# Two expert layers of a hybrid network: rows gathered from a table in memory, at indices found by one-hot products

### What does this kernel compute?

```python
def _L2_ffn_ref(hidden_states, gate_weight, w1, w2):     # 16 experts, two for each token
    gate_logits = x @ gate_weight.T
    top_vals, top_idx = jax.lax.top_k(gate_logits, TOP_K)
    routing_w = jax.nn.softmax(top_vals, axis=-1)
    mask = jnp.any(top_idx[:, :, None] == jnp.arange(E)[None, None, :], axis=1)
    h = jax.nn.silu(jnp.einsum('td,efd->tef', x, w1))
    counts = jnp.sum(mask, axis=0)
    h_sum = jnp.einsum('tef,te->ef', h, mask.astype(h.dtype))
    h_mean = h_sum / jnp.maximum(counts, 1)[:, None].astype(h.dtype)
    y_mean = jnp.einsum('ef,edf->ed', h_mean, w2)
    out = jnp.einsum('tk,tkd->td', routing_w, y_mean[top_idx])
...
def _L3_ffn_ref(x, Ws, bs, W1, b1, W2, b2):               # 8 experts, one for each token
    logits = xt @ Ws + bs
    probs = jax.nn.softmax(logits, axis=-1)
    routes = jnp.argmax(probs, axis=-1)
...
        h = jax.nn.gelu(xt @ w1 + bb1, approximate=False)
        return h @ w2 + bb2
...
    t = t + _L2_ffn_ref(_ln_t(t), ...)
    t = t + _L3_attn_ref(_ln_t(t), ...)
    t = t + _L3_ffn_ref(_ln_t(t), ...)
```

### What does the change do?

`slots` is gone from both layers, and with it the zeros, the scatter of rows, and the block between routing and experts. In its place:

- A table in DRAM of 4097 rows, row 0 zero. SP writes each image's normalised rows to it inside `attend` and `attend_linear`, as they become ready (16 transfers of 128 KB each); `rows` loses its column of token numbers.
- A new helper, `ordering`, is used by both expert stages, which now choose and route themselves. `choose` is the old choice with bf16 results; `count` makes the two counting products in bf16; `order` makes the running sums with one scan, and the place of each choice as before.
- The places are then inverted. For 16 token tiles at a time (four chunks in layer 2, two in layer 3) DVE compares tile numbers and lane numbers with iota rows (`tile_hot`, `lane_hot`) and multiplies `tile_hot` by the token's number in its tile plus one; POOL multiplies `tile_hot` by the token's tile number; PE multiplies the transposed `lane_hot` with both, summed over all chunks in one bank. The sum holds, for each slot, the table's row.
- POOL gathers each tile of 128 rows from the table with an indirect DMA of its own: 80 in layer 2 (L1603), into a ring of eight that waits for PE's transpose of eight tiles before; 40 in layer 3 (L1825), six ahead of the output scatters (L1839), which take their targets from the same sum (row minus one; for an empty slot a number beyond the last token).
- In layer 2 PE transposes the first weights in the expert stage itself, eight experts ahead of the counting products and eight behind them. `weigh_choices` (the mixing weights) comes after the first three `fetch`es on DVE. The wait for layer 3's last inputs is now PE's.

```diff
@@ attend (attend_linear alike, without the zero row)
+            @block.sync
+            def _(sp):
+                sp.wait_ge(zero_row_set, 1)
+                sp.dma_start(table[0:1, :], zero_row[:]).then_inc(table_written, 16)
+                for k in range(IMAGES):
+                    sp.wait_ge(rows_ready, IMAGES + k + 1)
+                    sp.dma_start(table[1 + N * k:1 + N * (k + 1), :].rearrange("(a p) c -> p a c", p=128),
+                                 rows[:, 2 * k:2 * k + 2, :]).then_inc(table_written, 16)
+                sp.wait_ge(table_written, 16 * (IMAGES + 1))
...
@@ ordering (new)
+    def number_tiles(pool):
+        for q in range(CHUNKS):
+            at = q % (TILES // CHUNK) * CHUNK
+            pool.wait_ge(tile_hot_ready, q + 1)
+            nc.gpsimd.tensor_tensor(numbers[:, q % 2, :, 1, :], tile_hot[:, q % 2],
+                                    over(number16[:, at:at + CHUNK, None], [128, CHUNK, tiles]), ALU.mult)\
+                .then_inc(tile_numbers, 1)
...
+    def invert(pe):
+        for q in range(CHUNKS):
+            pe.wait_ge(own_numbers, q + 1)
+            pe.wait_ge(tile_numbers, q + 1)
+            for j in range(CHUNK):
+                mm = nc.tensor.matmul(ps[:, INDEX, 0:2 * tiles], lane_hot[:, q % 2, j, :],
+                                      numbers[:, q % 2, j].rearrange("p a s -> p (a s)"),
+                                      start=q == 0 and j == 0, stop=q == CHUNKS - 1 and j == CHUNK - 1)
+            mm.then_inc(inverted, 1)
...
+    def order(dve):
+        dve.wait_ge(counted, 1)
+        link(dve, nc.vector.tensor_tensor_scan(rising[:].rearrange("p e t -> p (e t)"), restart[:],
+                                               ps[:, TOTAL, 0:TILES * experts], 0.0, ALU.mult, ALU.add))
...
+        for q in range(CHUNKS):
...
+            if q >= 2:
+                dve.wait_ge(inverted, q - 1)
+            nc.vector.tensor_tensor(tile_hot[:, q % 2], over(number16[:, None, 0:tiles], [128, CHUNK, tiles]),
+                                    over(tile16[:, k, at:at + CHUNK, None], [128, CHUNK, tiles]), ALU.is_equal)\
+                .then_inc(tile_hot_ready, 1)
+            nc.vector.tensor_tensor(lane_hot[:, q % 2], over(number16[:, None, :], [128, CHUNK, 128]),
+                                    over(lane16[:, k, at:at + CHUNK, None], [128, CHUNK, 128]), ALU.is_equal)
+            dve.wait_ge(tile_hot_ready, q + 1)
+            nc.vector.tensor_scalar(numbers[:, q % 2, :, 0, :], tile_hot[:, q % 2], consts["next"][:, 0:1], None,
+                                    ALU.mult).then_inc(own_numbers, 1)
+        dve.wait_ge(inverted, CHUNKS)
...
+        nc.vector.tensor_copy(source[:], found[:, 1, :]).then_inc(source_ready, 1)
...
@@ expert_sums
-                load_slots(sp, slots, xs, loaded, turned, S2)
...
+                cast_constants(pool)
+                number_tiles(pool)
+                pool.wait_ge(source_ready, 1)
+                for s in range(S2):
+                    if s >= RING:
+                        pool.wait_ge(turned, s - RING + 1)
+                    nc.gpsimd.indirect_dma_start(
+                        out=xs[:, s % RING, :], out_offset=None, in_=table[:, :],
+                        in_offset=bass.IndirectOffsetOnAxis(ap=source[:, s:s + 1], axis=0))\
+                        .then_inc(loaded[s % RING], 16)
...
@@ expert_outputs
+                for s in range(AHEAD):
+                    gather(s)
+                for s in range(S3):
+                    if s + AHEAD < S3:
+                        gather(s + AHEAD)
                     pool.wait_ge(y_ready, s + 1)
...
+                        out=outputs[:, :], out_offset=bass.IndirectOffsetOnAxis(ap=target[:, s:s + 1], axis=0),
+                        in_=y[:, s % BODY, :], in_offset=None, bounds_check=TOKENS - 1,
```

More of the change, by code:

```diff
@@ L331, in _, with attend @@
                             widen(b)
-def attend(nc, xf, tokens, rows, weights, consts, q_bias, key_scales, v_bias, o_bias, pick, window_mask, gate, logits,
-           ps):
+def attend(nc, xf, tokens, rows, table, weights, consts, q_bias, key_scales, v_bias, o_bias, pick, window_mask, gate,
+           logits, ps):
     ident = consts["ident"]
@@ L628, in turn_rows @@
                         mm = nc.tensor.transpose(ps[:, TURN, N + a * 128:N + (a + 1) * 128],
-                                                 rows[:, 2 * image(n) + a, 0:C], ident)
+                                                 rows[:, 2 * image(n) + a, :], ident)
                     mm.then_inc(rows_turned, 1)
@@ L861, in _, with attend_linear @@
                             take_logits(n - 6)
-def attend_linear(nc, xf, tokens, rows, w, consts, parity, o_bias, gate, logits, ps):
+def attend_linear(nc, xf, tokens, rows, table, w, consts, parity, o_bias, gate, logits, ps):
     ident = consts["ident"]
@@ L934, in attend_linear, with _ @@
         with nc.Block() as block:
+            @block.sync
+            def _(sp):
+                for n in range(IMAGES):
+                    sp.wait_ge(rows_ready, n + 1)
+                    sp.dma_start(table[1 + N * n:1 + N * (n + 1), :].rearrange("(a p) c -> p a c", p=128),
+                                 rows[:, 2 * n:2 * n + 2, :]).then_inc(table_written, 16)
+                sp.wait_ge(table_written, 16 * IMAGES)
             @block.gpsimd
@@ L1083, in turn_rows @@
                     for a in range(2):
[L1084 removed]
+                        mm = nc.tensor.transpose(ps[:, TURN, a * 128:(a + 1) * 128], rows[:, 2 * n + a, :], ident)
                     mm.then_inc(rows_turned, 1)
@@ L1488 @@
 BODY = 8
-GROUPED = 4
 def past(s, tiles):
@@ L1598, in _, with take_weights @@
             def _(act):
+                def take_weights(e):
+                    act.wait_ge(w1_turned, e + 1)
+                    nc.scalar.activation(w1T[:, e, :], ps[:, W1 + e % 4, :], ACT.Copy).then_inc(w1_taken, 1)
+                for e in range(E2):
+                    take_weights(e)
+                exponential(act)
                 def take(s, r):
@@ L1913, in _ @@
                 sp.wait_ge(stored, 16 * 8)
-CONSTS = {"ident": 128, "group": 128, "before": 128, "ones": 128, "index": E2, "row": 1,
-          "token": TILES, "tile": S2, "part": 128 // E2}
+CONSTS = {"ident": 128, "group": 128, "before": 128, "ones": 128, "index": E2, "row": 1, "next": 1,
+          "tile": 128, "part": 128 // E2}
 def build(nc, a, out):
@@ L2090, in build @@
         first_input.close()
-        attend(nc, xf, tokens, rows, weights, consts, q_bias, key_scale, v_bias, o_bias[:, 0, :], pick, window, gate2,
+        attend(nc, xf, tokens, rows, table, weights, consts, q_bias, key_scale, v_bias, o_bias[:, 0, :], pick, window, gate2,
                logits2, ps)
@@ L2116, in _ @@
                     .then_inc(last_in, 16)
-        attend_linear(nc, xf, tokens, rows, weights[2], consts, key_scale[:, 1], o_bias[:, 1, :], gate3, logits3, ps)
-        route(nc, "route3", E3, K3, S3, logits3, gate3_bias, consts, rows, slots3, position, tile_expert[:, 0:S3], weight3, None,
-              None, ps)
-        with nc.Block() as block:
-            @block.sync
-            def _(sp):
-                sp.wait_ge(last_in, 16 * (FC + 3))
-        expert_outputs(nc, slots3, outputs, tile_expert, experts3, b1_rows, consts, ps)
-        add_outputs(nc, outputs, weight3, tokens, normed, out, consts, ps)
+        attend_linear(nc, xf, tokens, rows, table, weights[2], consts, key_scale[:, 1], o_bias[:, 1, :], gate3, logits3, ps)
+        expert_outputs(nc, table, spare, logits3, gate3_bias, outputs, tile_expert[:, 0:S3], weight3, experts3, b1_rows,
+                       last_in, consts, ps)
+        add_outputs(nc, outputs, weight3, tokens, rows, out, consts, ps)
 def constants():
```

482 lines of the change are left out of this document (249 added, 233 removed).

### Where does the old version spend its time?

The page is one execution under the profiler, slowest core; times in us unless marked ns, Lnnn a source line. Parts: engine busy times, 40 slices in busy tenths (PEclk is TensorE's granted clock), DMA queues, the critical chain, the costliest instruction groups (busy, mean ns, idle before and its releaser), DMA issues. The chain is left out here.

```text
span 1053.2 us, 21746 instructions
## 1 busy us (share of the span) xinstructions
PE 728.9 (69%) x7785; PEld 566.0 (54%) x7785; DVE 592.0 (56%) x1486; ACT 409.7 (39%) x801; POOL 405.6 (39%) x538
## 2 busy tenths in 40 slices
PE   1266899999999999985000299973988882019993
PEld 1124566666677777763000299951666661019982
DVE  1555567777666666645400299963566654018873
ACT  0154355565554444432000177700766651004331
POOL 0046102121257676780677200001555540744550
PEclk9977799999999999996555599956999995559995
DMA  6800000000000000006111122106000005112215
GB/s 184 278 0 1 1 2 1 2 2 2 2 2 2 2 2 2 2 2 198 41 52 52 48 61 68 42 0 180 2 1 2 2 2 101 50 50 60 56 48 159
DMA packets 58171, 46.46 MB, mean 44 GB/s; under 512 B 4579, under 2 KB 50647, under 8 KB 58083
## 3 DMA queue, kind: packets, MB, share of 16 engines
q1 hardware_dynamic: 53730, 36.86, 12.6%
q0 software_dynamic: 4352, 8.42, 2.5%
HBM read 26.87 MB, written 18.91 MB: 43 GB/s over the span
## 5 line engine op out<-in xcount | busy, mean ns | idle before, releaser
L781 DVE TENSOR_REDUCE attend_negmax<-ps 128x4 f32<-128x1024 f32 (+1 forms) x128 | 139.8, 1092 | 100.7 <-PE ps L521 99.8
L704 ACT ACTIVATE attend_prob<-ps 128x1024 f32<-128x1024 f32 (+1 forms) x128 | 110.6, 864 | 161.8 <-PE ps L538 161.5
L521 PE MATMUL ps<-attend_key,attend_query 32*128 32x256 f32 (+2 forms) x1024 | 130.5, 373 | 11.1 <-DVE attend_negmax L781 9.9
L538 PE MATMUL ps<-attend_query,attend_key 32*128 32x256 f32 (+2 forms) x1024 | 127.9, 345 | 0.0
L1391 POOL DMA_INDIRECT slots<-rows,position x96 | 94.3, 982 | 69.7 <-issue 52.4
L521 PEld LDWEIGHTS ps<-attend_key,attend_query 32*128 32x128 f32 x1024 | 82.6, 191 | 53.7 <-issue 48.6
L530 PE MATMUL ps<-attend_maxT,pick 32*128 32x256 f32 (+2 forms) x512 | 100.6, 389 | 0.5 <-ACT attend_prob L704 0.5
L1530 PE MATMUL ps<-const_all,sums_xs 128*128 128x128 f32 x80 | 22.3, 281 | 98.2 <-DMA sums_xs<-slots 98.1
L1547 DVE COPY sums_own<-w1T 128x512 f32 x80 | 34.1, 426 | 90.1 <-issue 84.5
L1558 PE MATMUL ps<-sums_xT,sums_own 128*128 128x128 f32 x640 | 83.4, 280 | 0.0
L1558 PEld LDWEIGHTS ps<-sums_xT,sums_own 128*128 128x128 f32 x640 | 78.9, 194 | 2.1 <-issue 1.4
(11 more groups left out here) (314 smaller groups left out, 1782.8 us busy)
## 6 DMA issues: line engine op xcount, KB each, us to landing
slots<-route_zero SPq DMA_DIRECT2D x20, 256.0 KB, 3.7
sums_xs<-slots SPq DMA_DIRECT2D x20, 256.0 KB, 2.8
w<-in_L_ffn_w SPq DMA_DIRECT2D x1, 4096.0 KB, 31.0
slots<-route_zero SPq DMA_DIRECT2D x10, 258.0 KB, 7.4
expert_xs<-slots SPq DMA_DIRECT2D x10, 258.0 KB, 2.9
x<-in_x SPq DMA_DIRECT2D x4, 512.0 KB, 9.2
experts<-in_L_ffn_W SPq DMA_DIRECT2D x1, 2048.0 KB, 8.5
experts<-in_L_ffn_W SPq DMA_DIRECT2D x4, 512.0 KB, 9.4
```

The source lines that it names most:

```text
L521: return nc.tensor.matmul(ps[:, SCORE + i, at:at + width], query[rows, n % 3, a * 128:(a + 1) * 128], key[rows, n % 3, odd, from_:from_ + ...
L538: return nc.tensor.matmul(ps[:, KEY_SCORE + i, at:at + width], key[rows, n % 3, odd, b * 128:(b + 1) * 128], query[rows, n % 3, from_:from ...
L704: nc.scalar.activation(of_pair(t // 4, t % 4)[:, :, 0:wide], ps[:, KEY_SCORE:KEY_SCORE + 2, 0:wide], ACT.Exp).then_inc(prob_ready, 1)
L781: last = nc.vector.tensor_reduce(out=negmax[:, s // 4 % 2, :, r:r + 2, odd].rearrange("p a r -> p r a"), in_=ps[:, SCORE:SCORE + 2, 0:2 * ...
```

### How fast was the old version?

| what | us |
|---|---|
| median of three runs | 1054.7 (1053.21 to 1055.83) |
| the profiled execution's own time | 1055.12 |
| span of its trace, first to last instruction | 1053.2 |
| gate and attentions, to the last copy of logits | 0 to 477.8 |
| layer 2: routing on DVE, PE and ACT | 480.7 to 505 |
| layer 2: scatter to `slots`, end of block | 505 to 594 |
| layer 2: expert loop | 594 to 685 |
| layer 2: means | 685 to 718 |
| linear attention | 718 to 874 |
| layer 3: routing, scatter, end of block | 877.6 to 943 |
| layer 3: expert loop, end of block | 943 to 1032 |
| last sums and stores | 1032 to 1053 |

### What was expected?

Bound before: POOL's scatter chain, then PE's loops; afterwards POOL's indirect DMAs. Layer 2 −40.9 (−39.4 with semaphore clears) and layer 3 −12.7 (−11.4), together −50.8, take 1055.1 to 1004 us, range 978 to 1035.

### Faster or slower?

New time over old: 0.957, so faster.

The changed kernel takes 1008.9 us (median, 1007.31 to 1011.03), beside 1053.95 for the kernel before on the same chip: a ratio of 0.957 (95% interval 0.955 to 0.960). The forecast was 1004 (978 to 1035). The profiled execution took 1008.03, its span is 1006.3.

| stage | before | forecast | after |
|---|---|---|---|
| layer 2: choice to the end of its expert loop | 204.3 | 163.4 | 160.2 (481.75 to 641.9) |
| layer 3: choice to the end of its expert block | 154.3 | 141.6 | 147.8 (836.18 to 984.0) |
| all the rest of the span | 694.6 | 697.4 | 698.3 |

What follows compares the result with a forecast made beforehand.

Steps and rivals of the forecast that it cites:

- Rival A: POOL bounds both expert loops, as the forecast summed; 1004 us (992 to 1016), chance 0.52.
- C: Both loops: DVE's copies stall POOL's DMAs 0.2 to 0.3 us each; about 1031 us (1016 to 1050), chance 0.18.
- the prediction's own sign: Expert loops: main term wrong if indirect DMAs of 1.2 us and more are common; layer 3 pairs 2.55 to 2.7.
- Gathers, layer 2: Layer 2's loop: 80 gathers at a pitch of 1.275 us, 102.0, plus stalls of 0.05 each, 4.
- One-hot part, layer 2: Before layer 2's gathers: DVE and POOL take turns over four chunks of 7.3 us, 29.2 (10 to 33).
- rival B: The one-hot part overlaps on DVE and POOL and nothing stalls; 983 us (972 to 992), chance 0.18.
- Counts and order, layer 2: Layer 2's routing: two bf16 counting products, 1.0 us where 3.7 stood; order, 7.4 where 12.1 stood.
- End of layer 2: After layer 2's gathers: a DRAIN of 6.8 us, with the last tile's way (some 5.5) hidden beneath it.
- Layer 3's loop: From the first output scatter: 73 indirect DMAs on POOL, 93.1 us, stalls 3.7, last scatters at PE's pace +2.9.
- D: Both loops: each indirect DMA waits out a whole DVE copy; 1086 us, slower than before, chance 0.06.
- E: Layer 3's loop: PE's clock falls to 1.2 GHz, 36 tiles cost +47 us; 1051 us, chance 0.03.
- F: Gathers wait at each ring slot, or rows land so late that PE starves; about 1050 us, chance 0.03.

### Why was the prediction right, and where its terms were off?

- *The mechanism.* Gathers in the loop instead of scatters ahead of it, POOL as the new bound of both loops: in layer 2 shown by the halved products, which leave the loop at its length; in layer 3 by the copies on ACT, with which POOL's 80 DMAs take 8.9 us less and the loop 7.5. Rival A is what happened, with a part of C in layer 3. By the prediction's own sign, indirect DMAs of 1.2 us and more, its main term is wrong in layer 3 (18 of 80, and pairs 2.73 us apart where 2.55 to 2.7 was named) and right in layer 2 (1 of 80).
- *Gathers, layer 2.* Forecast 102.0 + 4.0; measured 103.0. A gather costs 0.94, 0.03 less than the scatter it was priced by; the reason given for that price, one address for each row, isn't what the halved rows show. Stalls are 0.05 each, as taken, but partly by luck: they were taken from layer 3's copies, and a third of the 3.7 us is the first gather's.
- *One-hot part, layer 2.* Forecast 29.2, measured 24.6 (500.79 to the last multiply's end, 525.4). That the engines take turns was right, and rival B's overlap fell. Two prices were too high: POOL's bf16 multiply needs 2.2 (4.30 less the time until DVE's comparison ended at 504.48), not 2.9, and DVE's multiply 0.34 behind it (0.55 without POOL), not 0.65. The comparisons took 1.49 and 2.28, as forecast from fp32 rows: the rule of the Trainium skill weighed in the prediction ("VectorE: DVE Perf Modes", what auto-detection checks) agrees, an operand broadcast along its last axis keeps bf16 at the fp32 rate.
- *Counts and order, layer 2.* 2.1 and 8.5 where 1.0 and 7.4 were taken. The products of 512 columns began 0.89 apart, at a granted clock of 0.50 in their stretch (1.2 GHz, the lower level), after PE had rested for 2.80. The price came from 0.33 for 384 columns in attention, where the clock was 1.00; that makes 0.44 for 512, and they took twice that. In the order the multiply of a bf16 choice with a transposed view of the sums took 1.07, not 0.69. Which of the two, type or view, makes it dear wasn't tried.
- *End of layer 2.* 10.0 where 6.8 was taken. The DRAIN alone was priced right: with the zero rows spread the block ends 6.7 after the last gather. In the kernel after two steps failed by one cause, the slow landings of the last tiles. The DRAIN itself ended 8.7 us after the last gather (624.4 + 16.16 = 640.56), as the last rows landed only at 637.25; and the last tile's way, which the prediction hides beneath it, took until 641.9. No row of the kernel before could show that, as nothing there read one row many times.
- *Choice, table and last products, layer 2.* The choice took 8.5 where 9.5 was taken for it and the table; the table's 0.3 shows ahead of it instead, where DVE's idle time grew from 2.89 to 3.62. The last products took 3.5, as taken.
- *Layer 3 to the first gather and from there to the first scatter.* 19.8 and 12.6 where 21.0 and 12.9 were taken.
- *Layer 3's loop.* From the first to the last scatter 107.2 where 93.1 + 3.7 + 2.9 = 99.7 was taken: the step that failed is the stalls' size, carried over from a loop in which POOL waited for each `y` anyway, and so began when DVE's copy was nearly over: of the 34 scatters beside a copy in the kernel before, 30 start 0.53 to 0.81 us behind the start of a copy of 0.76. With POOL as the bound its DMAs begin anywhere in the tile, and meet a copy of 0.76 or the moment ahead of it in 38 of 80 cases. The 73 DMAs from the first scatter on carry 10.2 us above their shortest, where 3.7 was taken. Without the copies the loop takes 99.7, the forecast to a tenth, but that is luck: the forecast holds 3.7 of stalls and 25.2 of gaps and waits, the run 2.1 and 27.4. So a part of rival C came in, in layer 3 only: a mean excess of 0.14 of the 0.2 to 0.3 that it was priced at.
- *Landing and DRAIN.* 1.4 and 6.6, forecast 1.2 and 6.8.
- *The other rivals.* *B* fell in both its parts (its terms add to 982, not 983). *D* needed 0.38 for each DMA, where 0.05 and 0.14 were measured; *E* fell, the granted clock being 0.98 in layer 3's loop; of *F*'s waits at the ring there are 12 in 80 gathers, 3.7 us with the 0.30 between two DMAs.

The total was nearer than its parts, and that is luck: layer 2's −3 and layer 3's +6 partly cancel, and layer 2's −3 is itself made of −4.6 (one-hot part), −3.0 (gathers), −1.0 (choice), +1.1 and +1.1 (counts, order) and +3.2 (end).

### What carries over to other kernels?

When work moves onto an engine that had slack, price its disturbances anew: a stall that was paid out of waiting becomes part of the pitch, and can be taken off by giving the disturbing copies to another engine (here ACT: 107.2 to 99.7 us for the loop). An indirect DMA of 64 rows costs POOL nearly what one of 128 does (0.90 and 0.94 us), so count DMAs. Padding that all points at one address isn't free (1008.9 to 1002.9 us when it was spread).

### What did the runs show of the hardware?

- Where every empty slot reads one 512-byte row of DRAM, gathers land up to 6.3 us after their issue, beside a median of 2.6; with 128 different zero rows 3.7 at most.
- POOL's time for an indirect DMA is 0.90 us for 64 rows and 0.94 for 128, with 0.30 to the next.
- The DRAIN at a block's end takes 6.6 us after 80 indirect DMAs on POOL (layer 3), 0.082 for each, and 0.082 to 0.083 after 32, 40 and 64 in the kernel before. It ends later where landings are late: 8.7 us after layer 2's last gather, and 6.6 with the zero rows spread.
- A bf16 multiply of 1280 elements by a per-partition number took DVE 0.55 us alone and 2.61 beside POOL; the reduction of 512 elements took 0.68 us beside POOL's gathers as it did before without them, and the 47 gathers that met one were 0.02 us longer than the shortest.
